# Windowed attention with a new order for its first three tiles, norm and gate in one block, first expert's output earlier

## The diff under test

In windowed attention the first three tiles are issued in an order written out by hand, tile 0's keys ahead of its queries, and the separate preparation stage is gone: the rotary table is scaled in the attention's own VectorE program after the first copy, the MLP's weights at the next to last tile, its bias at the end. In the mixture the norm and the gate are one block by groups of eight tiles, with the power on GpSimd; the gate multiplies by weights repeated sixteen times over its columns, loaded at the start of the kernel, and writes the rows that the search reads, from which the token-major scores are transposed. Initial memsets and two copies move to GpSimd or into the search. In the experts the first output is computed and scattered ahead of the third gather. In the program of ScalarE a table load is added at the end of the MLP.

```diff
-start_loads([(X[:], x_in.rearrange("(t p) c -> p t c", p=P)), (idt[:], ident), (keep_sb[:], keep)])
+start_loads([(X[:], x_in.rearrange("(t p) c -> p t c", p=P)), (idt[:], ident), (keep_sb[:], keep), (wgT[:], wg)])
...
+            def bias_mm():
+                after(pe, "q_sq", NT - 1)
+                after(pe, "q_cos", NT - 1)
+                after(pe, "q_sin", NT - 1)
+                for c in range(2 * HC):
+                    last = nc.tensor.matmul(psF[:, 0, c:c + 1], W1[:, c, :], lb[:], start=True, stop=True)
+                last.then_inc(prep_mm, 1)
+
+            h_turn(0)
+            k_mm(0)
+            q_mm(0)
+            h_turn(1)
+            v_mm(0)
+            k_mm(1)
+            q_mm(1)
+            k_turn(0)
+            h_turn(2)
+            q_turn(0)
+            v_mm(1)
+            scores(0)
+            q_mm(2)
+            k_mm(2)
+            for i in range(NT + 1):
+                if inside(i + 2) and i > 0:
                     k_mm(i + 2)
-                if inside(i):
+                if inside(i) and i > 0:
                     k_turn(i)
...
                     h_turn(i + 3)
                 if inside(i - 1):
                     values(i - 1)
-                if inside(i):
+                if i == NT:
+                    bias_mm()
+                if inside(i) and i > 0:
...
+            tables = comb[:].rearrange("p t x a d -> p (t x) (a d)")
+            h_copy(0)
...
+            nc.vector.tensor_tensor(tables, tables, qkrow[:].rearrange("p a d -> p (a d)").unsqueeze(1)
+                                    .to_broadcast([P, 2 * TPB, 2 * HD]), ALU.mult).then_inc(prep, 1)
+            sums(0, 1, "k")
+            floor(0, 1, "k")
+            h_copy(1)
+            k_norm(0)
+            dve.wait_ge(prep, p0 + 1)
+            rotary(0, 1, t2, "q_sin", "q_sum")
+            dve.wait_ge(W["q_sq"], base["q_sq"] + 1)
+            rotary(0, 0, t1, "q_cos", "q_done")
...
+                if i == NT - 1:
+                    nc.vector.tensor_scalar(W1g[:], W1[:], lg[:], None, ALU.mult)
+                if i == NT:
+                    dve.wait_ge(prep_mm, p0 + 1)
+                    nc.vector.tensor_tensor(b1f[:], b1c[:], psF[:, 0, 0:2 * HC], ALU.add)
...
-            for u in range(NT):
+            pool.wait_ge(prep, p0 + 1)
+            k_rotary(0)
+            k_sum(0)
+            q_sum(0)
+            q_scale(0)
+            k_rotary(1)
+            q_sum(1)
+            q_scale(1)
+            k_sum(1)
...
+            act.preload_act_table_set("natural_log_exp_and_others")
...
-def windowed_prep(l):
...
-            nc.vector.tensor_scalar(W1g[:], W1[:], lg[:], None, ALU.mult)
...
+        arrive()
+        windowed_attention([(W2[:], w2[l].rearrange("(a p) n -> p a n", p=P))] )
...
-def late_init():
...
+def norm_gate(target, ahead):
...
+            fetch(sp, ahead)
+            for g in range(groups):
+                sp.wait_ge(M["normed"], rounds * mixes + 2 * g + 2)
+                sp.wait_ge(M["normed_a"], rounds * mixes + 2 * g + 2)
+                sp.dma_start(yd.rearrange("(t p) c -> p t c", p=P)[:, 8 * g:8 * g + 8], Z[:, 8 * g:8 * g + 8, :]
+                             ).then_inc(stored, 16)
             sp.dma_start(target.rearrange("(t p) c -> p t c", p=P), X[:]).then_inc(stored, 16)
...
+            for g in range(groups):
+                ts = slice(8 * g, 8 * g + 8)
+                pool.wait_ge(M["var"], groups * mixes + g + 1)
+                nc.gpsimd.tensor_scalar(tmpa[:, ts], var[:, ts], 1e-5, None, ALU.add).then_inc(M["eps"], 1)
+                pool.wait_ge(M["eps"], groups * mixes + g + 1)
+                nc.gpsimd.tensor_tensor(rstd[:, ts], tmpa[:, ts], mhalf[:].to_broadcast([P, 8]), ALU.pow).then_inc(M["rstd"], 1)
+            if mixes == 0:
+                nc.gpsimd.memset(onesf[:], 1.0)
+                nc.gpsimd.memset(lv[:], 1.0)
+                nc.gpsimd.memset(lvp[:], 0.0)
...
+                pe.wait_ge(M["normed"], rounds * mixes + r + 1)
+                pe.wait_ge(M["normed_a"], rounds * mixes + r + 1)
                 reach(pe, "gT", r - 1)
...
             def scores(r):
-                reach(pe, "gT", r + 1)
-                reach(pe, "wide", r - 1)
+                if mixes == 0 and r == 0:
+                    pe.wait_ge(M["wrep"], 1)
+                pe.wait_ge(M["gT"], rounds * mixes + r + 1)
+                reach(pe, "S", r - 1)
+                nc.tensor.matmul(psF[:, r % 2, :], wrep[:], gt[:, r % 2, :], start=True, stop=True).then_inc(M["g"], 1)
+
+            def rows(r):
+                pe.wait_ge(M["S"], rounds * mixes + r + 1)
+                reach(pe, "SC", r - 1)
                 for j in range(4):
-                    last = nc.tensor.matmul(psP[:, r % 2, j * EX:(j + 1) * EX], gt[:, r % 2, j * P:(j + 1) * P],
-                                            wgT[:], start=True, stop=True)
-                last.then_inc(M["g"], 1)
-
-            def rows(r):
-                reach(pe, "wide", r + 1)
-                reach(pe, "S", r - 1)
-                for j in range(4):
-                    last = nc.tensor.transpose(psF[:, r % 2, j * P:(j + 1) * P],
-                                               wide[:, r % 2, j, :], idt[:])
-                last.then_inc(M["rep"], 1)
+                    last = nc.tensor.transpose(psP[:, r % 2, j * P:(j + 1) * P], S[:, (4 * r + j) * P:(4 * r + j + 1) * P], idt[:])
+                last.then_inc(M["rows"], 1)
 
...
+            def spread(r):
+                act.wait_ge(M["g"], rounds * mixes + r + 1)
                 nc.scalar.copy(S[:, 4 * P * r:4 * P * (r + 1)], psF[:, r % 2, :]).then_inc(M["S"], 1)
 
-            for r in range(rounds + 2):
+            def normed(r):
+                act.wait_ge(M["shift"], groups * mixes + r // 2 + 1)
+                for t in (4 * r + 2, 4 * r + 3):
+                    last = nc.scalar.activation(Z[:, t, :], X[:, t, :], ACT.Identity, bias=tmpb[:, t:t + 1], scale=rstd[:, t:t + 1])
+                last.then_inc(M["normed_a"], 1)
+
+            normed(0)
+            for r in range(rounds + 1):
+                if r + 1 < rounds:
+                    normed(r + 1)
                 if r < rounds:
                     turned(r)
-                if r >= 2:
-                    rows(r - 2)
+                if r >= 1:
+                    spread(r - 1)
...
+            def stats(g):
+                for t in range(8 * g, 8 * g + 8):
+                    last = nc.vector.bn_stats(st[:, t, :], X[:, t, :])
+                last.then_inc(M["stats"], 1)
+
+            def moments(g):
+                ts = slice(8 * g, 8 * g + 8)
+                dve.wait_ge(M["stats"], groups * mixes + g + 1)
...
+                nc.vector.scalar_tensor_tensor(var[:, ts], tmpb[:, ts], 0.25, var[:, ts], ALU.mult, ALU.add).then_inc(M["var"], 1)
+
+            def shifts(g):
+                ts = slice(8 * g, 8 * g + 8)
+                dve.wait_ge(M["rstd"], groups * mixes + g + 1)
+                nc.vector.scalar_tensor_tensor(tmpb[:, ts], mean[:, ts], -1.0, rstd[:, ts], ALU.mult, ALU.mult
+                                               ).then_inc(M["shift"], 1)
+
+            def norm(r):
+                for t in (4 * r, 4 * r + 1):
+                    last = nc.vector.tensor_scalar(Z[:, t, :], X[:, t, :], mean[:, t:t + 1], rstd[:, t:t + 1],
+                                                   ALU.subtract, ALU.mult)
+                last.then_inc(M["normed"], 1)
+
+            def tokens(r):
+                dve.wait_ge(M["rows"], rounds * mixes + r + 1)
                 nc.vector.tensor_copy(SC[:, 4 * r:4 * r + 4, :],
-                                      psP[:, r % 2, 0:4 * EX].rearrange("p (t e) -> p t e", e=EX))
-                reach(dve, "rep", r - 1)
-                for j in range(4):
-                    last = nc.vector.tensor_copy(wide[:, r % 2, j, :].rearrange("p (e k) -> p e k", e=EX),
-                                                 psP[:, r % 2, j * EX:(j + 1) * EX].unsqueeze(2).to_broadcast([P, EX, P // EX]))
-                last.then_inc(M["wide"], 1)
+                                      psP[:, r % 2, :].rearrange("p (t e k) -> p t e k", t=4, e=EX)[:, :, :, 0]
+                                      ).then_inc(M["SC"], 1)
+
+            stats(0)
+            moments(0)
+            stats(1)
+            moments(1)
+            for g in range(groups):
+                shifts(g)
+                norm(2 * g)
+                norm(2 * g + 1)
+                if g + 2 < groups:
+                    stats(g + 2)
+                    moments(g + 2)
+                if g > 0:
+                    tokens(2 * g - 2)
+                    tokens(2 * g - 1)
+            tokens(2 * groups - 2)
+            tokens(2 * groups - 1)
...
+            if n_m["mix"] == 0:
+                dve.wait_ge(load_done, n_load[0])
+                nc.vector.tensor_copy(value[:, :, :, 0], tokh[:].rearrange("p (t e) -> p t e", e=EX))
```

(198 more changed lines are left out.)

## What the kernel has to compute

```python
x = x + 0.5 * F(layernorm(x))   # twice over (DEPTH = 2): windowed attention with l2-normed q, k and rotary tables, then a gated MLP
x = x + A(layernorm(x))         # attention over a band of 32 tokens
x = x + 0.5 * F(layernorm(x))
x = x + 0.5 * M(layernorm(x))   # 8 experts
x = x + L(layernorm(x))         # linear attention
x = x + 0.5 * M(layernorm(x))

def M(x):                       # x: 4096 x 128
    scores = (x @ Wg.T).T       # 8 x 4096
    top_vals, token_idx = top_k(scores, 512)
    token_w = softmax(top_vals, axis=-1)
    xg = x[token_idx]           # 8 x 512 x 128
    h = silu(xg @ W1.T) * (xg @ W3.T)
    y = (h @ W2.T) * token_w[..., None]
    return zeros_like(x).at[token_idx].add(y)
```

## The kernel as it stood

| what | value |
|---|---|
| median of 3 runs | 2770.62 us (2765.4 to 2770.66) |
| the profiled execution, its own time | 2766.47 us |
| span of that execution | 2764.7 us, 77546 instructions |
| busy: TensorE, weight load | 2259.1 us (82%), 1652.1 us (60%) |
| busy: VectorE, ScalarE, GpSimd | 1925.5 us (70%), 1455.9 us (53%), 1193.0 us (43%) |
| mean granted TensorE clock | 0.908 of full speed |
| share of the chain that ended last | GpSimd 2%, issue 1%, the rest below 1% |

### One profiled run, no edit

The page is one execution under the profiler, slowest core; times in us unless marked ns, Lnnn a source line. Parts: engine busy times, 40 slices in busy tenths (PEclk is TensorE's granted clock), DMA queues, the critical chain, the costliest instruction groups (busy, mean ns, idle before and its releaser), DMA issues. The chain is left out here.

```text
span 2764.7 us, 77546 instructions
## 1 busy us (share of the span) xinstructions
PE 2259.1 (82%) x28660; PEld 1652.1 (60%) x28660; DVE 1925.5 (70%) x4906; ACT 1455.9 (53%) x4076; POOL 1193.0 (43%) x1220
## 2 busy tenths in 40 slices
PE   2999798999769999996899988999774472996175
PEld 1777585777647777774677775777663241565043
DVE  5877667877655555555787766788676853996882
ACT  2888636888346666665788734888431012332011
POOL 1777406777113333331777614777300282110056
PEclk9999999999889999998999989999985686997577
DMA  2111201111102222222111110111012031002012
GB/s 80 36 37 37 60 8 32 37 37 37 53 14 60 60 57 58 58 58 70 32 39 37 37 40 19 37 38 40 17 56 65 13 41 39 2 2 62 0 29 34
DMA packets 118943, 108.41 MB, mean 39 GB/s; under 512 B 39472, under 2 KB 96816, under 8 KB 117808
## 3 DMA queue, kind: packets, MB, share of 16 engines
q1 hardware_dynamic: 107312, 95.10, 13.5%
q0 software_dynamic: 11264, 8.40, 2.3%
HBM read 27.01 MB, written 12.58 MB: 14 GB/s over the span
## 5 line engine op out<-in xcount | busy, mean ns | idle before, releaser
L613 POOL TENSOR_TENSOR t<-t 128x256 f32<-128x256 f32 x256 | 180.6, 727 | 436.0 <-DVE t L523 436.0
L627 POOL TENSOR_TENSOR t<-qn,comb 128x512 f32<-128x512 f32 x256 | 321.9, 1280 | 0.0
L941 POOL TENSOR_TENSOR qk<-t 128x512 f32<-128x512 f32 x128 | 162.2, 1291 | 352.8 <-issue 293.6
L480 ACT ACTIVATE prob<-psS,negmax 128x128 f32<-128x128 f32 x1024 | 279.3, 392 | 0.5 <-DVE negmax L568 0.4
L532 DVE COPY kRs<-psS 128x512 f32<-128x512 f32 x128 | 88.6, 692 | 209.5 <-PE psS L338 209.5
L892 DVE TENSOR_TENSOR t<-psF,comb 128x1024 f32<-128x1024 f32 x128 | 155.9, 1220 | 99.2 <-PE psF L722 95.0
L1795 POOL DMA_INDIRECT xg<-yd,idx x64 | 62.4, 975 | 330.8 <-DVE idx L1931 313.1
L523 DVE TENSOR_TENSOR t<-psF,comb 128x512 f32<-128x512 f32 x256 | 174.1, 680 | 18.2 <-PE psF L315 11.8
L613 POOL TENSOR_TENSOR qk<-t 128x256 f32<-128x256 f32 x256 | 183.5, 741 | 0.0
L487 ACT COPY probT<-psPO 128x512 f32<-128x512 f32 x256 | 148.9, 583 | 61.8 <-PE psPO L367 60.7
L540 DVE TENSOR_REDUCE ss<-sq 128x8 f32<-128x512 f32 x256 | 173.0, 676 | 9.2 <-ACT sq L440 9.2
(11 more groups left out here) (300 smaller groups left out, 6223.4 us busy)
## 6 DMA issues: line engine op xcount, KB each, us to landing
VA<-V SPq DMA_DIRECT2D x256, 130.0 KB, 2.4
VW<-V SPq DMA_DIRECT2D x256, 65.0 KB
VW<-V SPq DMA_DIRECT2D x256, 32.5 KB
comb<-in_rope_a SPq DMA_DIRECT2D x4, 1024.0 KB, 6.5
yd<-Z SPq DMA_DIRECT2D x2, 2048.0 KB, 9.1
H<-Z SPq DMA_DIRECT2D x128, 31.8 KB
WA<-in_wqkv SPq DMA_DIRECT2D x4, 768.0 KB, 4.1
E<-in_ew SPq DMA_DIRECT2D x2, 1024.0 KB, 7.1
```

The costliest lines, as they stand in the source:

```text
L480: last = nc.scalar.activation(prob[:, q, s, :], psS[:, q, s * P:(s + 1) * P], ACT.Exp, bias=negmax[:, q, s:s + 1])
L613: return nc.gpsimd.tensor_tensor(out[:, a, :, 32 * h:32 * h + 32], x[:, a, :, 32 * h:32 * h + 32], y[:, a, :, 32 - 32 * h:64 - 32 * h], AL ...
L627: last = nc.gpsimd.tensor_tensor(out[:, 1], qn[:, 1], comb[:, u % TPB, x, 1].unsqueeze(1) .to_broadcast([P, HG, HD]), ALU.mult)
L941: last = nc.gpsimd.tensor_tensor(qk2[:, u % 2, :, :, 32 * h:32 * h + 32], t1[:, :, :, 32 * h:32 * h + 32], t2[:, :, :, 32 - 32 * h:64 - 32 ...
```

## Timing with the edit

The kernel now needs 1.5% less time.

The changed kernel took 2727.42 us (median of 4 runs, 2724.87 to 2731.67), the kernel before 2768.68 us beside it (4 runs): 41 us less, a ratio of 0.9854 with a 95% interval of 0.9836 to 0.9871. The profiled execution took 2731.67 us, the slowest of the four; its span is 2729.8 us, 34.9 less than the span before.

The account below looks back on a forecast made before the run. It took engines waiting in line at three places as the bound, with the gate bound by TensorE at half clock. Attention 20, mixtures 21, experts 5, less 1 for the earlier gate-weight load: 45 us, so 2726 us, range 2706 to 2746.

Parts of the forecast that it names:

- the overlap: Norm and gate: first transposes wait for about half of the norm; about 9 us go per mixture, 18 in both.
- about the same: Gate: TensorE's work per round hardly changes, one wide multiplication in place of four narrow ones; no saving counted.
- 5 us a call: Windowed attention, four calls: gain from preparation inside and keys before queries, 20 us in all.
- the preparation's 3.2 us: Windowed attention's start: they disappear as a stage, the rotary table's 2.29 us falling into VectorE's waits, bias work going last.
- the first scores perhaps 2 us earlier: Windowed attention's start: taking keys before queries on GpSimd brings the first scores perhaps 2 us earlier.
- The clock fall that the prediction feared as the way to slower: Attention's start: starved TensorE falls to half clock, some 15 us lost a call, 60 in four, 2786 us; chance of slower 0.03.
- 2.5 us a mixture: Experts: gain from moving the first scatter up by about 6 us, less a delay; 5 us in all.
- VectorE waits for expert 0: Experts: these waits delay the third expert's indices; no separate size, netted into 2.5 us per mixture.
- the 3 us counted: First mixture: the memsets and copies moved out of it give about 3 us more.

## Review

### Why the total came out right and three of its terms did not

**The main cause is the gate, twofold.** The kernel gained 41 us by its medians. Between the two profiled executions the span fell by 34.9 us; norm and gate of the two mixtures fell by 36.3, from 45.6 and 45.8 us to 27.8 and 27.3, and the other stages together gave 1.4 back. Of the two changes there, each alone gives over half. With the wide multiplication but the whole norm first, a block took 34.7 and 34.3 us and the kernel 2745.8; with the norm overlapped but the gate's four eight-column multiplications a round kept, 35.4 and 2747.3. (Of the 11 us a block that the wide multiplication without overlap gave, 0.4 and 1.2 us are the regrouped norm ahead of it.) The gains do not add up: overlapped, the second mixture's wide gate waits for normed tiles and takes 21 us from its first transposes in place of 18.

**The prediction took the overlap for all of it.** It read TensorE as busy 25.36 of 27 us at half clock, kept the gate's work per round "about the same" and counted 9 us a mixture for the overlap. The overlap by itself was worth 10.3 us, so that term was sized well. (The norm proper left TensorE idle for 17.6 us; the 1.78 us that the prediction read as work in the norm's 20 us were the gate's own first transposes.) The step that failed is the silent one, that the clock would stay at 0.50: with one 512-column multiplication a round it was granted 0.95 over the last 17 us. Where the whole norm came first, a round of the wide gate took 1.73 us at full clock, against 3.31 before. Twice 1.73 is 3.46, so by this estimate a wide round at half clock would indeed have cost about the same. On TensorE the two forms differ in nothing but these multiplications: the transposes are eight a round in both, and 128 matmul instructions in the gate became 80. The busy share told nothing of the clock: it was 94% at 0.50. The Trainium skill, Trainium Kernel Development and Optimization, section Performance Expectations, calls matmul busy time a bad metric for how close a kernel is to roofline, because matmuls are pipelined; the trace agrees that it misleads, but no run here shows that reason.

**Attention was expected to gain 5 us a call, and gained 1.2.** That the preparation's 3.2 us would vanish as a stage was right. With the preparation inside and the old order of tiles, the first products with values came 11.8 us earlier over the four calls, in sum close to 4 x 3.2, but 1.4 to 4.6 call by call. With the new order they came only 4.7 earlier in the changed kernel, and 5.9 to 7.5 earlier in three runs that keep this order and change only the mixture. The step that failed is "the first scores perhaps 2 us earlier", counted as time won: tile 0's scores did come 4.4 us earlier in the first call, but the loop can only go on with tiles 1 to 3, and these had been pushed back. Tile 0's exponentials stood ahead of tile 2's squares on ScalarE; tile 1's keys, ready at 64.8, were transposed at 73.1. The clock fall that the prediction feared as the way to slower, at 15 us a call, did occur in small: 0.66 to 0.75 over about 5 us at the end of every call's opening. So the order won nothing; what it cost is less clear. At equal granted clock it cost 0.3 to 0.5 us a call. The rest goes with the clock, above all in the second call: 23.1 us at 1.00 in the only profile of the old order with the preparation inside, 26.8 at 0.87 in all four of the new. That the new order itself lowers the clock there is not shown. The chain of waits is read from the trace; no run moved tile 1's transposes alone.

**The experts were expected to gain 2.5 us a mixture, and lost 2.6.** In the second mixture the first scatter moved up 6.5 us, as said. The price, "VectorE waits for expert 0", was named but too small: the third expert's indices came 3.2 us later and the fourth's 6.1. Part of the latter is TensorE at half clock (granted 0.50) in the second expert, whose up-projections took 6.2 us in place of 3.7. From then on GpSimd's gathers and scatters follow each other almost without a pause, so the delay stays to the end. With the experts alone put back the stage took 124.2 and 123.8 us again, which shows the loss of 5.3 us; the total, 2725.4, is too close to the changed kernel's to show it.

**Right sum, wrong terms.** The forecast was 45 us less, 2726, and the median 2727.42. In the traces norm and gate gave 18 us more than the 18 counted, attention 15 less than its 20, and the experts 10 less than their 5. The memsets and copies moved out of the first mixture gave the 3 us counted, and everything else is within 3. So an error in the gate hid most of two others, and the median fell 6 us further than the span of the profiled execution, the slowest of four. That the sum came within 2 us of the median was luck.

### What to carry to other kernels

Where a stage is bound by TensorE at half clock, ask what shapes it multiplies before pricing an overlap: the same answer from one wide product can be worth as much as the overlap. An early first result is worth nothing when the steady loop behind it needs the next tiles, and it can cost time when every engine's program puts it ahead of them. Before a few microseconds are put down to an order, compare stretches at equal granted clock: the same opening took 26.8 us and 28.4. Follow one item further than the change does: the second tile and the fourth expert showed what the first ones hid.

### What the runs showed of the hardware

TensorE stayed at 0.50 for 27 us while 25.4 of them were busy, on transposes and eight-column multiplications; it rose within about two rounds when 512-column multiplications took their place, overlapped or not. The power of 128x8 values took GpSimd 1.65 to 1.68 us, where ScalarE's logarithm and exponential of 128x32 values had taken 0.32 and 0.23 in a norm before. With the preparation inside and the old order, three of the four openings of attention took 26.0 to 26.4 us and one 23.1, where the granted clock was 1.00; the others had 0.80 to 0.94. In the new order the first call's opening took 28.2 and 28.4 us in two profiles, at 0.88, and 26.8 in two others, at 0.94, with the same program of attention.
